# LayerNorm statistics by ones-matmuls inside the K/V loop, and output weights cast in their own load

### What does this kernel compute?

```python
xn = layernorm(x)                                   # over the last axis, eps 1e-5
Q = relu(xn @ Wq.T + bq) * decay                    # decay = exp(-pos / n)
K = relu(xn @ Wk.T + bk) * decay
V = xn @ Wv.T + bv                                  # per head, d = 128
KV = einsum('bhnd,bhne->bhde', K, V);  Ksum = K.sum(axis=2)
s = (einsum('bhnd,bhde->bhne', Q, KV) / (Q . Ksum + 1e-6)) @ Wo.T + bo
xn2 = layernorm(xn) * ln_weight + ln_bias
g = silu((xn2 @ sign(W).T) * max|W| * gamma + beta)
return x + s * g
```

### What does the change do?

It has four parts.

1. Statistics: the sums over features are made by TensorE alone, as 128x1 matmuls of x and of its squares (bf16 weights) against a column of ones, accumulated in PSUM over all 16 chunks; the adds of VectorE and GpSimd go. Square follows the cast of each quarter, in f32 from the load buffer, into two buffers.
2. Other half: it takes the same path as the own half (f32 load by the SyncE and ScalarE queues, cast and square on ScalarE), one slab behind each of tiles 0, 2, 4 and 6 of the first slice; its flush comes behind tile 7. The casting loads and the separate function go. x is read in rows of 1 KB out of `xT` and `xoT`; the repacked copies go. The second weight slice is loaded at the start, behind the first.
3. Output weights: no bf16 copy in DRAM; each column block is loaded from f32 `woT` by a casting DMA of the GpSimd queue.
4. V's eviction moves from ScalarE to VectorE, and the waits for the rank-2 operands stand ahead of the 16 matmuls of a tile.

```diff
-        s1 = es_sl.enter_context(nc.sbuf_tensor("s1", [128, 256], F32))
-        s2 = es_sl.enter_context(nc.sbuf_tensor("s2", [128, 256], F32))
+        xsq = [es_sl.enter_context(nc.sbuf_tensor(f"xsq{i}", [128, D // 2], BF16))
+               for i in range(2)]
...
         load_kv_slices(0)
+        load_kv_slices(1)
...
-    def emit_slab2(ps, bmA, bmB):
+    def emit_slab2(ps, banks4):
...
             for q in range(NQ):
                 p = q % 2
                 eng_d, semn = ("sync", "lt0") if p == 0 else ("scalar", "lt1")
                 dL = dma(eng_d, xf[p][:, :].rearrange("p (kc t) -> p kc t", t=256),
-                         ap[src][blk:blk + KCq * 128, :].rearrange(
-                             "(kc p) t -> p kc t", p=128),
+                         ap[src].rearrange("(kc p) t -> p kc t", p=128)[
+                             :, q * KCq:(q + 1) * KCq, pl * 256:(pl + 1) * 256],
                          semn, deps=xf_r[p].users)
...
                     deps=[dL])
+                dQ = sc(lambda E, p=p: E.activation(
+                    out=xsq[p][:, :], in_=xf[p][:, :], func=AF.Square),
+                    deps=sq_r[p].users)
...
-                        d1 = ve(lambda E, xsl=xsl: E.tensor_tensor(
-                            out=s1[:, :], in0=s1[:, :], in1=xsl, op=ALU.add),
-                            deps=[casts[q], d1])
-                        d2 = ve(lambda E, k2=k2: E.tensor_tensor(
-                            out=s2[:, :], in0=s2[:, :],
-                            in1=xsq[:, k2 * 256:(k2 + 1) * 256], op=ALU.add),
-                            deps=[dQ, d2])
...
+                        dMs[sub] = te(lambda E, kc=kc, sg=sg, bm=bm: E.matmul(
+                            out=pb[bm][:, 0:1],
+                            lhsT=xbf[:, kc * SEQ + sg * 128:kc * SEQ + sg * 128 + 128],
+                            rhs=onescol[:, :], start=(kc == 0), stop=(kc == KC - 1)),
+                            inc=(kc == KC - 1),
+                            deps=([dC, d_ones] if k2 == 0 else []))
+                        dSs[sub] = te(lambda E, kc=kc, col=col, p=p, bs=bs: E.matmul(
+                            out=pb[bs][:, 1:2],
+                            lhsT=xsq[p][:, col:col + 128],
+                            rhs=onescol[:, :], start=(kc == 0), stop=(kc == KC - 1)),
+                            inc=True,
+                            deps=([dQ] if k2 == 0 else []))
...
         for ps in range(TC // 2):
-            emit_slab2(ps, 1, 2)
+            emit_slab2(ps, (1, 2, 0, 3))
         flush_half(0)
         emit_wsum(0, 2, 3)
-
-        d_own_done = ("ac", P.cur("ac"))
-        load_kv_slices(1, extra=[d_own_done])
...
-                bank_take(kb, deps=[dW[dt][0]] + d_sl[tc])
+                bank_take(kb, deps=[dW[dt][0], d_bk, fl[0], dKR[dt]] + d_sl[tc])
...
-                dEV = sc(lambda E, vb=vb, vbuf=vbuf, tc=tc: E.activation(
+                dEV = ve(lambda E, vb=vb, vbuf=vbuf, tc=tc: E.tensor_scalar(
...
                 if dt == 0 and own_side:
-                    start_tc = TC - 1 - TC // 2
-                    if start_tc <= tc < TC - 1:
-                        emit_oth_stats(tc - start_tc, kb, vb)
-                    if tc == TC - 2:
+                    if tc % 2 == 0:
+                        emit_slab2((TC + tc) // 2, (kb, vb, 1 - kb, 5 - vb))
+                    if tc == TC - 1:
                         flush_half(1)
...
-            dWo[do] = wslice_dma("woTb", WcolO[b], do * 128, 128, osem[b],
-                                 deps=wo_r[b].users + [d_wocs[do // 2]], eng="sync")
+            dWo[do] = wslice_dma("woT", WcolO[b], do * 128, 128, osem[b], deps=wo_r[b].users)
...
-            d_wocs.append(dma("gpsimd", ap["woTb"][:, cb:cb + 256],
-                              ap["woT"][:, cb:cb + 256], "wx"))
```

More of the change, by code:

```diff
@@ L44, in build_program @@
 def build_program(D=2048, TOWN=1024, DTILE=512, debug=False):
-    NQ_ = 4
     KC = D // 128
@@ L63, in build_program @@
     dram("xoT", (D, TOWN))
-    dram("xq", (NQ_ * (TOWN // 256) * (D // NQ_), 256))
-    dram("xoq", (NQ_ * (TOWN // 256) * (D // NQ_), 256))
     for w in ("wqT", "wkT", "wvT", "woT", "wsT"):
@@ L75, in build_program @@
     dram("sr1", (2 * TOWN // 128, 128), F32, kind="Internal")
-    dram("woTb", (D, D), BF16, kind="Internal")
     dram("yT", (D, TOWN), kind="ExternalOutput")
@@ L196, in barrier @@
         def barrier():
-            tgt = {s: P.cur(s) for s in SEMS if s != "wx"}
+            tgt = {s: P.cur(s) for s in SEMS}
             for eng in P.ENGS:
@@ L252, in build_program @@
         onescol = epre(nc.sbuf_tensor("onescol", [128, 1], BF16))
-        onescf = epre(nc.sbuf_tensor("onescf", [128, 1], F32))
         Mb = epre(nc.sbuf_tensor("Mb", [128, NT], F32))
@@ L276, in build_program @@
         d_ones = ve(lambda E: E.memset(onescol[:, :], 1.0))
-        d_ones = ve(lambda E: E.memset(onescf[:, :], 1.0))
         es_xb = ExitStack()
@@ L284, in build_program @@
         xf_r = [Res(), Res()]
-        xsq = es_sl.enter_context(nc.sbuf_tensor("xsq", [128, D // 2], BF16))
-        s1 = es_sl.enter_context(nc.sbuf_tensor("s1", [128, 256], F32))
-        s2 = es_sl.enter_context(nc.sbuf_tensor("s2", [128, 256], F32))
-        s_r = Res()
+        xsq = [es_sl.enter_context(nc.sbuf_tensor(f"xsq{i}", [128, D // 2], BF16))
+               for i in range(2)]
         ksem = ("wl0", "wl1")
@@ L292, in build_program, with load_kv_slices @@
         dW = {}
-        def load_kv_slices(dt, extra=()):
+        def load_kv_slices(dt):
             p = dt % 2
-            dWk = wslice_dma("wkT", WkB[p], dt * DTILE, DTILE, ksem[p],
-                             deps=wkr[p].users + list(extra))
+            dWk = wslice_dma("wkT", WkB[p], dt * DTILE, DTILE, ksem[p], deps=wkr[p].users)
             wkr[p].users = []
@@ L320, in build_program @@
         sq_r = [Res(), Res()]
-        def emit_slab2(ps, bmA, bmB):
+        def emit_slab2(ps, banks4):
+            bAm, bAs, bBm, bBs = banks4
             sgA = 2 * ps
-            src = "xq"
+            own = sgA < TC
+            src = "xT" if own else "xoT"
             pl = (sgA % TC) // 2
             scolA = sgA * 128
-            off = 0
+            off = 0 if own else 2 * TC
             casts = []
-            dQs = []
+            for b in banks4:
+                bank_take(b)
+            dMs = {0: None, 1: None}
+            dSs = {0: None, 1: None}
             for q in range(NQ):
@@ L332, in emit_slab2 @@
                 eng_d, semn = ("sync", "lt0") if p == 0 else ("scalar", "lt1")
-                blk = (q * (TOWN // 256) + pl) * KCq * 128
                 dL = dma(eng_d, xf[p][:, :].rearrange("p (kc t) -> p kc t", t=256),
-                         ap[src][blk:blk + KCq * 128, :].rearrange(
-                             "(kc p) t -> p kc t", p=128),
+                         ap[src].rearrange("(kc p) t -> p kc t", p=128)[
+                             :, q * KCq:(q + 1) * KCq, pl * 256:(pl + 1) * 256],
                          semn, deps=xf_r[p].users)
@@ L343, in emit_slab2 @@
                     deps=[dL])
-                xf_r[p].users.append(dC)
-                casts.append(dC)
[L346 to L354, removed]
+                dQ = sc(lambda E, p=p: E.activation(
+                    out=xsq[p][:, :], in_=xf[p][:, :], func=AF.Square),
+                    deps=sq_r[p].users)
@@ L355, in emit_slab2 @@
+                sq_r[p].users = []
+                xf_r[p].users.append(dQ)
+                casts.append(dC)
                 for k2 in range(KCq):
                     kc = q * KCq + k2
[L357 to L368, removed]
-                        d1 = ve(lambda E, xsl=xsl: E.tensor_tensor(
-                            out=s1[:, :], in0=s1[:, :], in1=xsl, op=ALU.add),
-                            deps=[casts[q], d1])
-                        d2 = ve(lambda E, k2=k2: E.tensor_tensor(
-                            out=s2[:, :], in0=s2[:, :],
-                            in1=xsq[:, k2 * 256:(k2 + 1) * 256], op=ALU.add),
-                            deps=[dQ, d2])
@@ L376, in emit_slab2 @@
-                sq_r[0].users.append(d2)
+                    for sub in range(2):
+                        sg = sgA + sub
+                        bm = bAm if sub == 0 else bBm
+                        bs = bAs if sub == 0 else bBs
+                        col = k2 * 256 + sub * 128
+                        dMs[sub] = te(lambda E, kc=kc, sg=sg, bm=bm: E.matmul(
[10 more added lines that the diff above has]
+                            deps=([dQ] if k2 == 0 else []))
@@ L377, in emit_slab2 @@
+                sq_r[p].users.append(dSs[1])
             for sub in range(2):
@@ L379, in emit_slab2 @@
                 sl = sg % TC
[L380 to L402, removed]
+                bm = bAm if sub == 0 else bBm
+                bs = bAs if sub == 0 else bBs
+                bank_prod(bm, dMs[sub])
+                bank_prod(bs, dSs[sub])
```

(71 more changed lines are left out.)

### Where does the old version spend its time?

The page is one execution under the profiler, slowest core; times in us unless marked ns, Lnnn a source line. Parts: engine busy times, 40 slices in busy tenths (PEclk is TensorE's granted clock), DMA queues, the critical chain, the costliest instruction groups (busy, mean ns, idle before and its releaser), DMA issues.

```text
span 1343.0 us, 15653 instructions; the slowest of 8 cores (1331.9 to 1343.0 us)
## 1 busy us (share of the span) xinstructions
PE 975.4 (73%) x4433; PEld 427.5 (32%) x4433; DVE 312.7 (23%) x609; ACT 257.5 (19%) x391; POOL 238.5 (18%) x274
## 2 busy tenths in 40 slices
PE   0000390333899999999999999999644379985898
PEld 0000130111343444344444443444322234432343
DVE  0344402222002000010000000400367725531343
ACT  1223110111111111111111111122233312235000
POOL 2000232333003810276000000343204400000000
PEclk9999995666899999999999999999755589987899
DMA  9322196000007100445000000678598065512886
GB/s 149 84 84 62 19 150 83 0 1 0 1 1 102 25 0 1 59 68 48 0 1 0 1 0 1 83 75 78 50 106 98 10 162 150 150 47 75 228 222 181
DMA packets 157808, 89.26 MB, mean 66 GB/s; under 512 B 71536, under 2 KB 153632, under 8 KB 157728
## 3 DMA queue, kind: packets, MB, share of 16 engines
q0 software_dynamic: 75840, 37.77, 24.5%
q1 hardware_dynamic: 75360, 37.91, 10.2%
q10 hardware_dynamic: 6528, 12.58, 3.5%
HBM read 117.60 MB, written 16.79 MB: 100 GB/s over the span
## 4 chain that ended last, share of the span: by engine, by line
PE 63%; DMA 10%; DVE 9%; ACT 6%; issue 5%; POOL 4%; SPq 1%; DVEq 1%; ACTq 0%; POOLq 0%
PE pb L662 16%; PE pb L681 16%; PE pb L791 8%; PE pb L912 8%; PE pb L970 7%; DMA xf<-xq 5%; DVE otile L866 3%; DMA xbf<-xoq 3%; POOL s L583 3%; ACT gRaw L955 2%; DVE s L372 1%; PE pb L686 1%; PE pb L667 1%; PE pb L641 1%; ACT xsq L559 1%
## 5 line engine op out<-in xcount | busy, mean ns | idle before, releaser
L662 PE MATMUL pb<-WkB,xbf 128*128 128x512 bf16 x1024 | 243.5, 393 | 0.1
L681 PE MATMUL pb<-WvB,xbf 128*128 128x512 bf16 x1024 | 232.1, 380 | 0.0
L662 PEld LDWEIGHTS pb<-WkB,xbf 128*128 128x128 bf16 x1024 | 100.0, 101 | 119.3 <-issue 20.5
L970 PE MATMUL pb<-outT,WcolO 128*128 128x512 bf16 x512 | 118.7, 397 | 21.2 <-DVE outF L977 14.0
L681 PEld LDWEIGHTS pb<-WvB,xbf 128*128 128x128 bf16 x1024 | 94.9, 98 | 120.2 <-issue 14.5
L912 PE MATMUL pb<-xn2T,SgB 128*128 128x512 bf16 x512 | 114.3, 387 | 11.8 <-ACT SgB L901 11.8
L791 PE MATMUL pb<-xn_own,Wcol 128*128 128x512 bf16 x512 | 112.4, 383 | 2.1 <-DVE KVbf L719 2.1
L381 PE MATMUL pb<-onescf,s 128*128 128x1 f32 x16 | 4.5, 348 | 143.6 <-DVE s L369 143.0
L673 ACT ACTIVATE Ktile<-pb,grd 128x512 bf16<-128x512 f32 x64 | 44.1, 689 | 298.1 <-PE pb L667 260.9
L179 POOL DMA_DIRECT2D Wcol<-wqT x64 | 47.6, 770 | 270.0 <-DVE rows_o L745 222.8
L692 ACT ACTIVATE Vext<-pb,gr 128x512 bf16<-128x512 f32 x64 | 44.3, 692 | 204.0 <-PE pb L686 200.8
(11 more groups left out here) (103 smaller groups left out, 738.6 us busy)
## 6 DMA issues: line engine op xcount, KB each, us to landing
WsB<-wsT SPq DMA_DIRECT2D x64, 256.0 KB, 4.3
WkB<-wkT POOLq DMA_DIRECT2D x16, 512.0 KB, 13.2
WvB<-wvT POOLq DMA_DIRECT2D x16, 512.0 KB, 23.2
Wcol<-wqT POOLq DMA_DIRECT2D x64, 128.0 KB, 3.8
woTb<-woT POOLq DMA_DIRECT2D x8, 1024.0 KB, 38.2
WcolO<-woTb SPq DMA_DIRECT2D x64, 128.0 KB, 4.9
xres<-xT ACTq DMA_DIRECT2D x16, 512.0 KB, 5.4
yT<-outF SPq DMA_DIRECT2D x16, 512.0 KB, 5.2
```

Of the source, the lines that this page charges most:

```text
L662: te(lambda E, kc=kc, kb=kb, tc=tc, p=p: E.matmul(out=pb[kb][:, 0:DTILE], lhsT=xbf[:, kc * SEQ + tc * 128:kc * SEQ + tc * 128 + 128], rhs= ...
L681: te(lambda E, kc=kc, vb=vb, tc=tc, p=p: E.matmul(out=pb[vb][:, 0:DTILE], lhsT=xbf[:, kc * SEQ + tc * 128:kc * SEQ + tc * 128 + 128], rhs= ...
L970: dP = te(lambda E, kc=kc, bi=bi, b3=b3, tt=tt: E.matmul(out=pb[bi][:, 0:NT], lhsT=WcolO[b3][:, kc * 128:(kc + 1) * 128], rhs=outT[:, kc * ...
```

### What were the times without the change?

| | us |
|---|---|
| time, median of 3 runs (lowest, highest) | 1348.07 (1344.64, 1348.09) |
| profiled execution: its time, and its span on the slowest core | 1344.56, 1343.0 |
| PE busy | 975.4 (73%) |
| DVE, ACT, POOL busy | 312.7, 257.5, 238.5 |

### What happened to the run time?

The edit saved 5.9% of the run time.

The changed kernel takes 1268.45 us (median; 1263.04 the fastest) against 1347.25 us before, measured beside it: a ratio of 0.9413, 95% interval 0.9396 to 0.9430, so about 79 us less. The profiled execution took 1269.11 us.

What follows compares the result with a forecast made beforehand. Up to the eighth token tile, chains of engines taking turns were taken to bound the kernel, and behind it a nearly gapless TensorE. The sum was 1348 - 63 (head) + 3 (tail) = 1288 us, range 1258 to 1325.

Steps and rivals of the forecast that it cites:

- the head: Start up to the eighth token tile: engines taking turns bound it; tile 8 starts at 288 us instead of 351.5, 63 less.
- Own half: First half's statistics, before tile 0: slabs of some 52, 33, 25 and 18 us, ending near 128 us instead of 147.
- Other half: Between tiles 0 and 8: TensorE's 65.6 us of waits for GpSimd's sums go; it waits for each of four slabs instead.
- Tail: Last stage: output weights loaded as f32 and cast in the load raise the DMA share, adding 3 us.
- The strongest way to end slower: Loads stay near 10 us, tile 8 near 380 us, last stage DMA-bound for 26 us more: 1404 us; slower overall 0.11.

### Why was the prediction right, and where its terms were off?

The change made the kernel 79 us faster (ratio 0.9413); 60 us were forecast (1288 us, range 1258 to 1325). The direction and the place, the head up to the eighth token tile (tile 8) of the first K/V slice, were right: tile 8 starts 75.5 us sooner on the slowest core and 80.4 in the mean of the eight, where 63 were forecast. Of the terms, the own half and the tail were off.

**The main cause.** Until tile 8 the kernel was bound by engines that took turns. In the own half ScalarE cast all four quarters of a slab before the first square, and each square then waited for VectorE's adds, 5.1 us apart; in the other half TensorE waited 65.6 us for chains of GpSimd adds. Both were shown by doing one part alone: the new own half alone, with square behind each load and sums by TensorE, saves about 51 us (0.9621), TensorE's sums alone in the other half about 56 us (0.9581). The change has both and still wins only 79, since it gives part back. Its early second weight slice costs 8.5 us (0.9413 against 0.9350 with the slice loaded behind the own half). Its way of fetching the other half, f32 loads through ScalarE with TensorE waiting slab by slab, costs some 20 us more against the old casting loads and their place for the statistics (0.9350 against 0.9199). With the slice late and the old route put back the kernel is about 108 us faster than before. By these ratios 51 + 56 + 5 - 8.5 - 20 = 83.5 us, near the 79 measured, each part being known to some 3 us; the 5 is what the output weights' bf16 copy cost (0.9452 with the copy put back).

**Own half: the mechanism was right, the size short.** The prediction took a slab for two loads in turn and eight ScalarE passes, and had the four slabs at 52, 33, 25 and 18 us, ending near 128 us. They took 49.5, 31.2, 15.9 and 18.3, ending at 115: the step that failed is above all the third slab, 9 of the 13 us. It was reckoned with the weights still flowing; the trace shows them landed by about 73 us, ahead of the third slab's start at 81, loads of some 6.5 us there instead of 10.5, and the next load already under way while ScalarE works. Of these 13 us, 2.5 were lost again before tile 0 (15.5 us from the last square's end instead of 13). The term's credit needs dividing as well: with the order changed and VectorE's adds left in place the kernel took about 42 us less, so the order brings four fifths of the own half's gain and TensorE's sums the rest.

**Other half: right for the change, but the f32 route was no part of the gain.** TensorE was to wait for each of four slabs in program order, and two tiles with a slab between them were put at 33 us (the terms given for it add up to 31.9, and the whole sum to 287 us, not 288; neither matters). Tiles 1, 3, 5 and 7 start 34.7, 33.6 and 33.8 us apart on the slowest core. Tile 8 followed at 276 us instead of 288. Of these 12 us, 10.5 come from the own half; the last tile with its flush, 2.7 us shorter than allowed for, and slabs some 3 us longer nearly cancel. The prediction took the sums for the cost that falls away, and the run with TensorE's sums and nothing else confirms it: a block of statistics shrinks to 6.8 us though the casting loads land no earlier. What it did not see is that the old casting loads, with TensorE's sums, leave the kernel some 20 us faster than the f32 loads do.

**Tail: a cost that did not come.** 3 us were added for heavier loads of the output weights. The term failed because it priced DMA share: the share did rise (from 0.83 to 1.24 in one stretch), but the last stage took 138.9 us before and 139.0 after in the mean of the eight cores, and TensorE's waits for these loads 3.2 and 3.4 us. The slowest cores alone, 142.0 and 138.1 us, would suggest a gain there that the eight do not show. What became shorter is the gate stage ahead of it, 127.0 us before and 123.6 after, and 127.2 with the copy put back. What counted there was, in part, the queue: with the copy, SyncE issues twelve pieces of output weights, some 7 us, ahead of the gate's second block of weights, and TensorE waits 11.2 us for gate weights before and 9.3 after. That explains some 2 of the 3.4 us; the rest is open.

**The strongest way to end slower did not come.** It supposed loads near 10 us throughout beside the weights, and 26 us more in a DMA-bound last stage. The last stage did not get longer, and the own half's loads were 11 to 13 us only up to about 78 us, and 4 to 6.5 once the weights were in.

Not tried alone: V's eviction on VectorE, the waits for the rank-2 operands ahead of a tile's matmuls, and, in the other half, sums by VectorE alone, so it is open whether TensorE was needed there or GpSimd only had to go. The reading of x straight from `xT` in 1 KB rows made no difference that the loads show: undisturbed ones took some 4 us in either form (3.94 in the run with the own half alone, which reads the repacked copy, 4.01 in the one with the slice late, which doesn't).

### What carries over to other kernels?

When several engines pass a tile on to each other, look in the chain of waits for one engine finishing a whole block before the next may start; emitting each piece's follow-up work right behind its load can bring most of the gain: in the own half four fifths of it came with the sums still on VectorE. Take a bundle of changes apart even when it wins: here the two parts that paid were worth 107 us, and two companions that looked harmless took back some 28. Weigh a prefetch by what it holds up in its queue before weighing it by its bytes. And compare stages over all cores: the slowest core before against the slowest after put a gain of 3.9 us into a stage that the mean of eight shows unchanged.

### What did the runs show of the hardware?

GpSimd is a poor place for a chain of small adds. The groups of the kernel before, by form (busy us, mean ns of one, idle time before it):

```profile
L583 POOL TENSOR_TENSOR s<-s,xsq 128x256 f32<-128x256 f32 x60 | 40.2, 670 | 29.0 <-ACT xsq L559 18.6 <-POOL s L583 9.6 <-POOL s L576 0.8
...
L372 DVE TENSOR_TENSOR s<-s,xsq 128x256 f32<-128x256 f32 x60 | 25.5, 425 | 16.7 <-ACT xsq L348 11.7 <-DVE s L369 0.2
```

The same add takes 670 ns on GpSimd and 425 on VectorE, 1.6 times. The Trainium skill, page "GPSIMD Engine Reference", section "Engine selection", puts GpSimd at about twice VectorE's time for elementwise work with two inputs; the trace agrees in direction, with a smaller ratio at 256 elements. On TensorE the sums nearly vanish: in the changed kernel the 16 matmuls of 128x1 of the own half's last quarter are all issued by 115.8 us, within 0.9 us of the end of its square at 114.9.

A 512 KB load of x took 9 to 15 us beside the casting weight loads and 3.4 to 6.5 without them, whichever half it belonged to; moving the weights moves the slow loads, and what it saves depends on who waits there.
